# Second attention and feed-forward in one block, by token tiles

### Which function is being tuned?

```python
# one core: x (256, 256), ctx (256, 256); 16 heads of 16 in both cross attentions
x = x + xattn(layernorm(x), ctx, ctx, wq, wk, wv, wo)      # first cross attention
x = x + stack(layernorm(x))    # six layers, each: local attention (16 heads of 64), then a gated feed-forward
x = x + xattn(layernorm(x), ctx, ctx, Wq, Wk, Wv, Wo)      # second cross attention
z = layernorm(x)
w_gate, w_up, w_down = (w.astype(f32) / 127 for w in (w_gate, w_up, w_down))   # int32, hidden width 768
x = x + (silu(z @ w_gate.T) * (z @ w_up.T)) @ w_down.T
```

### Which lines change?

The second attention's context side (turn, keys, values, stacking of the keys) and tile 0's query side are issued in the last two half-steps of the stack, with buffers that the stack's weights have left. The rest of the second attention and the feed-forward are one block, which goes through sixteen items (tile, pair of heads) instead of eight pairs of both tiles, with tile 1's query side and tile 0's output projection and feed-forward in between. The feed-forward weights are one float32 tensor instead of a high and a low fp32r tensor, and its matmuls are single float32 matmuls of 128 columns (256 in the down projection). The 18 idle matmuls of the last half-step stay where they are; those of the second attention and feed-forward blocks are gone, but for four ahead of the first scores. The written orders of all five engines in the stack's twelve half-steps are new as well.

```diff
-PE_ORDER = chain("""wo.0.2 qk.1.1 weigh.1.2 turn.2.2 qk.2.1 weigh.2.2 turn.3.2 wo.1.2 tr.0.1 weigh.3.2 wo.2.2 wo.3.2 qk.3.1
-    tr.1.1 v.0.1 scores.0.1 tr.2.1 v.1.1 xnt.0.2 scores.1.1 hidden.0.2 hidden.1.2 hidden.2.2 tr.3.1 w2.0.2
-    turn.0.1 scores.2.1 xt.0.0 weigh.0.1 turn.1.1 scores.3.1 qk.0.0""")
...
+PE_ORDER = chain("""scores.3.2 turn.1.2 qk.0.1 qk.1.1 wo.0.2 weigh.1.2 turn.2.2 qk.2.1 weigh.2.2 turn.3.2 wo.1.2 tr.0.1
+    weigh.3.2 wo.2.2 wo.3.2 qk.3.1 tr.1.1 v.0.1 scores.0.1 tr.2.1 v.1.1 xnt.0.2 scores.1.1 hidden.0.2
+    hidden.1.2 hidden.2.2 tr.3.1 turn.0.1 w2.0.2 scores.2.1 xt.0.0 weigh.0.1""")
...
+X_ORDERS = ({
...
+}, {
+    "PE": jobs("""scores.0 scores.1 zt.0 scores.2 turn.0 scores.3 q.0 turn.1 scores.4 turn.2 weigh.0 scores.5 turn.3
+        qst.0 scores.6 scores.7 turn.4 turn.5 weigh.1 scores.8 qst.1 turn.6 scores.9 turn.7 scores.10 weigh.2
+        turn.8 scores.11 turn.9 scores.12 weigh.3 scores.13 turn.10 wo.0 turn.11 scores.14 turn.12 scores.15
+        weigh.4 turn.13 fzt.0 weigh.5 gate.0 turn.14 weigh.6 turn.15 up.0 weigh.7 rest.0 wo.1 down.0 fzt.1
+        up.1 gate.1 rest.1 down.1"""),
...
+    "ACT": jobs("""exp.0 exp.1 zt.0 exp.2 move.0 exp.3 exp.4 q_parts.0 exp.5 move.2 outputs.0 qst.0 exp.6 exp.7 move.4
+        outputs.1 qst.1 exp.8 exp.9 move.6 outputs.2 exp.10 move.8 exp.11 outputs.3 exp.12 move.10 exp.13
+        exp.14 outputs.4 move.12 exp.15 fzt.0 outputs.5 silu.0 outputs.6 move.14 outputs.7 silu.1 fzt.1
+        silu.2 silu.3"""),
+    "POOL": jobs("""q_dev.0 normalise.0 normalise.1 normalise.2 normalise.3 side.0 normalise.4 normalise.5 side.1
+        normalise.6 normalise.7 side.2 normalise.8 normalise.9 side.3 side.4 normalise.10 side.5 normalise.11
+        normalise.12 side.6 normalise.13 f_dev.0 side.7 normalise.14 side.8 normalise.15 f_dev.1"""),
+}, {
...
+}, {
+    "PE": jobs("""scores.3.10 qk.0.11 qk.1.11 turn.1.10 wo.0.10 qk.2.11 turn.2.10 weigh.1.10 tr.0.11 turn.3.10
+        weigh.2.10 wo.1.10 weigh.3.10 wo.2.10 wo.3.10 qk.3.11 tr.1.11 v.0.11 scores.0.11 tr.2.11 v.1.11
+        ct.0.0 xnt.0.10 scores.1.11 hidden.0.10 hidden.1.10 hidden.2.10 ck.0.0 w2.0.10 tr.3.11 turn.0.11
+        scores.2.11 weigh.0.11 kst.0.0 turn.1.11 scores.3.11 wo.0.11 cv.0.0 weigh.1.11 turn.2.11 kst.1.0
+        wo.1.11 weigh.2.11 turn.3.11 wo.2.11 weigh.3.11 kst.2.0 wo.3.11 zt.0.0 kst.3.0 q.0.0 qst.0.0 xnt.0.11
+        qst.1.0 hidden.0.11 hidden.1.11 hidden.2.11 w2.0.11"""),
...
+def stack_program(engine, order):
+
+    tail = X_ORDERS[2][engine]
+    known = set(tail)
+    return [job for job in half_steps(order) if job not in known] + tail
...
+class QuerySide:
...
+    def project(self, pe, out):
+        pe.wait_ge(self.ztl_ready, 1)
+        for k in range(KD):
+            pe.matmul(out[:, 0:DIM], self.zh[:, k, :], self.w_h[:, k, :], start=k == 0, stop=False)
+            pe.matmul(out[:, 0:DIM], self.zh[:, k, :], self.w_l[:, k, :], start=False, stop=False)
+            mm = pe.matmul(out[:, 0:DIM], self.zl[:, k, :], self.w_h[:, k, :], start=False, stop=k == KD - 1)
+        mm.then_inc(self.q_done, 1)
...
+        def project_context(out, at, signal):
+
+            pe.wait_ge(ctl_ready, 1)
+            pe.wait_ge(w_ready, later_unit(DEPTH, X_SLOTS - 1) + 1)
+            cols = slice(at * DIM, (at + 1) * DIM)
+            w_h, w_l = (w[:, 0:KD * XW].rearrange("p (k c) -> p k c", k=KD) for w in second.x_w)
+            for t in range(TILES):
+                for k in range(KD):
+                    tokens = slice(t * P, (t + 1) * P)
+                    rows = out[:, t * DIM:(t + 1) * DIM]
+                    pe.matmul(rows, second.ch[:, k, tokens], w_h[:, k, cols], start=k == 0, stop=False)
+                    pe.matmul(rows, second.ch[:, k, tokens], w_l[:, k, cols], start=False, stop=False)
+                    mm = pe.matmul(rows, second.cl[:, k, tokens], w_h[:, k, cols], start=False, stop=k == KD - 1)
+            mm.then_inc(signal, 1)
...
+def second_phase(nc, ctx, x_sum, y, ident, idle, second, d_ffn_w, d_out, out_stored):
...
+            columns = {"gate": [(0, f) for f in range(4)], "up": [(1, f) for f in range(4)],
+                       "rest": [(w, f) for w in range(2) for f in (4, 5)]}[what]
+            for j, (which, f) in enumerate(columns):
+                for k in range(KD):
+                    at = (which * KD + k) * HID + f * P
+                    mm = pe.matmul(out[:, j * P:(j + 1) * P], wd[:, at:at + P], fzt[:, t, k, :], start=k == 0,
+                                   stop=k == KD - 1)
+            mm.then_inc({"gate": gate_done, "up": up_done, "rest": rest_done}[what], 1)
...
+            elif use == "wo":
+                pe.wait_ge(otl_ready, XQ * (idx + 1))
+                cols = slice(idx * P, (idx + 1) * P)
+                for r in range(XQ):
+                    pe.matmul(out[:, 0:DIM], oth[:, r, cols], wo_h[:, r, :], start=r == 0, stop=False)
+                    pe.matmul(out[:, 0:DIM], oth[:, r, cols], wo_l[:, r, :], start=False, stop=False)
+                    mm = pe.matmul(out[:, 0:DIM], otl[:, r, cols], wo_h[:, r, :], start=False, stop=r == XQ - 1)
+                mm.then_inc(wo_done, 1)
...
+        def scores(i):
+            t, g = i // XPAIRS, i % XPAIRS
+            if i == 0:
+                keep_warm(pe, ps_pt[0][:], idle, 4)
+            if t:
+                pe.wait_ge(query.st_moved, g // 4 + 1)
+            queries = q_stacked if t else second.q_stacked
+            for h in range(2):
+                wait_ring("scores", i, h)
+                rows = slice(HALF * h, HALF * h + HALF)
+                pe.matmul(ring_bank("scores", i, h)[:, 0:SEQ], queries[rows, g, :], second.k_stacked[rows, g, :], start=True,
+                          stop=True).then_inc(sim_done, 1)
+
...
+        def exponentials(i):
+            for h in range(2):
+                act.wait_ge(max_ready, 2 * i + h + 1)
+                if i >= 2:
+                    act.wait_ge(pt_done, i - 1)
+                sc.activation(probs[:, i % 2, h, :], ring_bank("scores", i, h)[:, 0:SEQ], ACT.Exp, bias=nmax[:, i, h:h + 1],
+                              accum_out=rsum[:, i, h:h + 1]).then_inc(exp_done, 1)
...
+        def normalise(i):
+            pool.wait_ge(rinv_ready, i + 1)
+            part = probs[:, i % 2]
+            gp.tensor_tensor(part, part, rinv[:, i, :].unsqueeze(2).broadcast_to([P, 2, SEQ]), ALU.mult).then_inc(normed, 1)
+
+        def scale_weights(u):
+            cols = slice(512 * u, 512 * (u + 1))
+            pool.wait_ge(ints_in[u // (FFN_UNITS // 3)], 16)
+            gp.tensor_scalar(wd[:, cols], ints[:, cols], 1.0, 1.0 / 127.0, ALU.mult, ALU.mult).then_inc(wd_ready, 1)
...
+            sp.dma_start(ints[:, cols], d_ffn_w[:, cols]).then_inc(ints_in[i], 16)
+        for t in range(TILES):
+            sp.wait_ge(out_ready, t + 1)
+            sp.dma_start(d_out[t * P:(t + 1) * P, :], out_tile[:, t, :]).then_inc(out_stored, 16)
+        sp.wait_ge(out_stored, 16 * TILES)
...
-def ffn_phase(nc, ctx, y, ident, idle, d_out, wd_h, wd_l, out_stored):
...
-        def split3(out, lhs_h, lhs_l, rhs_h, rhs_l, start, stop, **kw):
-
-            pe.matmul(out, lhs_h, rhs_h, start=start, stop=False, **kw)
-            pe.matmul(out, lhs_h, rhs_l, start=False, stop=False, **kw)
-            return pe.matmul(out, lhs_l, rhs_h, start=False, stop=stop, **kw)
-
...
+        raw, c_q = kept("raw", [P, RAW_SLOTS, UNIT]), kept("second_q", [P, DIM])
+        second = SecondAttention(wh, wl, raw, c_q, slots(0, X_SLOTS))
         with nc.cleanup_on_exit(), ExitStack() as ctx:
-            stack_phase(nc, ctx, y, ident, idle, (rope_base, mask, prm, qks), (wh, wl), d_stack_w, d_c_w, d_b2)
-        c_at = (DEPTH * QKV_UNITS) % UNIT_SLOTS
-        assert c_at == 0
-        wd_h, wd_l = slots(X_SLOTS, UNIT_SLOTS - X_SLOTS)
+            stack_phase(nc, ctx, x_sum, y, c_rows, ident, idle, (rope_base, mask, prm, qks), (wh, wl), second, d_stack_w, d_c_w, d_b2,
+                        d_c_bias)
+        assert (DEPTH * QKV_UNITS) % UNIT_SLOTS == 0
         with nc.cleanup_on_exit(), ExitStack() as ctx:
-            ints = ctx.enter_context(nc.sbuf_tensor("ffn_ints", [P, 512 * FFN_UNITS], mybir.dt.int32))
-            attend_phase(nc, ctx, x_sum, y, c_rows, ident, idle, slots(c_at, X_SLOTS), d_c_bias, False, {"consts": ()},
-                         FfnSide(ints, wd_h, wd_l, d_ffn_w))
-        with nc.cleanup_on_exit(), ExitStack() as ctx:
-            ffn_phase(nc, ctx, y, ident, idle, d_out, wd_h, wd_l, out_stored)
+            second_phase(nc, ctx, x_sum, y, ident, idle, second, d_ffn_w, d_out, out_stored)
```

More of the change, by code:

```diff
@@ L46 @@
 HALVES = TILES * DEPTH
+XHEADS = 16
+XDH = DIM // XHEADS
+XPAIRS = XHEADS // 2
+XW = 3 * DIM
+XQ = XHEADS // 4
+HID = 768
+HT = HID // P
+FFN_UNITS = 3 * KD * HID // 512
+XROWS = P // 4
+W_UNITS = KD * XW // 512
+XUNITS = (KD * XW + XQ * DIM) // 512
+X_BANK_USES = ("st", "v", "zt", "ct", "q", "k", "wo")
+SECOND_BANK_USES = ("zt", "q", "qst", "wo", "fzt")
```

(139 more changed lines are left out.)

532 lines of the change are left out of this document (399 added, 133 removed).

### Where does the old version spend its time?

One profiled execution on the slowest core, in us unless ns is written; L12 is line 12 of the kernel. 1 busy time (PEld: TensorE's weight loads), 2 busy tenths in 40 slices (PEclk: granted clock), 3 DMA queues, 4 the chain that ended last, 5 costly groups with the idle time before them and its releaser, 6 DMA issues. The chain is left out here.

```text
span 546.7 us, 11069 instructions; the slowest of 8 cores (539.0 to 546.7 us)
## 1 busy us (share of the span) xinstructions
PE 498.3 (91%) x3708; PEld 380.1 (70%) x3723; DVE 356.1 (65%) x1100; ACT 358.2 (66%) x961; POOL 310.9 (57%) x353
## 2 busy tenths in 40 slices
PE   6997798999999999999999999999899988789687
PEld 2665465777777878777787877777687766556466
DVE  2676664769768686868768686867758622476633
ACT  3397037688786968698686978778576961158512
POOL 1087375876747686686847785574756621218600
PEclk8999999999999999999999999999989988999999
DMA  8600091112451024612443024512223000400000
GB/s 239 221 1 2 6 302 60 45 38 79 159 194 63 22 63 154 212 45 78 160 139 119 2 81 156 213 44 78 96 100 139 6 2 6 180 32 1 1 2 19
DMA packets 13760, 48.66 MB, mean 89 GB/s; under 512 B 1940, under 2 KB 5384, under 8 KB 12168
## 3 DMA queue, kind: packets, MB, share of 16 engines
q1 hardware_dynamic: 13704, 47.96, 26.1%
HBM read 46.91 MB, written 0.26 MB: 86 GB/s over the span
## 5 line engine op out<-in xcount | busy, mean ns | idle before, releaser
L635 ACT ACTIVATE probs<-probs,nbias,rn 128x128 f32<-128x128 f32 x192 | 92.6, 486 | 8.2 <-DVE nbias L472 7.9
L725 POOL TENSOR_TENSOR probs<-probs,rinv 128x512 f32<-128x512 f32 x48 | 50.3, 1048 | 76.9 <-DVE rinv L478 76.9
L720 POOL TENSOR_TENSOR rn<-ssc,minus_half 128x8 f32<-128x8 f32 x48 | 85.5, 1780 | 4.0
L378 PE MATMUL ps_mm<-xnT,w 128*128 128x128 f32 (+1 forms) x528 | 64.9, 285 | 4.2 <-DVE xnT L509 4.2
L378 PEld LDWEIGHTS ps_mm<-xnT,w 128*128 128x128 f32 (+1 forms) x528 | 63.0, 198 | 6.5 <-issue 6.5
L710 POOL TENSOR_TENSOR qk_tok<-qk_tok,rot_tmp 128x512 f32<-128x512 f32 x48 | 61.4, 1280 | 8.9 <-DVE rot_tmp L441 8.9
L265 PE MATMUL ps_mm<-wh,xth 128*128 128x512 f32 x144 | 66.2, 460 | 0.0
L603 ACT ACTIVATE squares<-ps_mm 128x512 f32<-128x512 f32 x48 | 28.6, 597 | 50.3 <-PE ps_mm L267 50.3
L267 PE MATMUL ps_mm<-wh,xtl 128*128 128x512 f32 x144 | 57.0, 396 | 0.0
L266 PE MATMUL ps_mm<-wl,xth 128*128 128x512 f32 x144 | 56.9, 395 | 0.0
L466 DVE CUSTOM_DVE_ANT_0 probs<-ps_sim,mask 128x128 f32<-128x128 f32 x192 | 44.2, 286 | 17.7 <-PE ps_sim L281 13.9
(11 more groups left out here) (248 smaller groups left out, 1145.8 us busy)
## 6 DMA issues: line engine op xcount, KB each, us to landing
raw<-in_stack_w SPq DMA_DIRECT2D x30, 512.0 KB, 5.4
w<-in_stack_w SPq DMA_DIRECT2D x6, 1408.0 KB, 10.2
wo<-in_stack_w SPq DMA_DIRECT2D x6, 1024.0 KB, 6.3
w<-in_stack_w SPq DMA_DIRECT2D x6, 768.0 KB, 6.0
first_raw<-in_stack_w SPq DMA_DIRECT2D x6, 512.0 KB, 12.8
ffn_ints<-in_ffn_w SPq DMA_DIRECT2D x3, 768.0 KB, 6.7
raw<-in_c_w SPq DMA_DIRECT2D x3, 512.0 KB, 6.7
a_raw_w<-in_a_w SPq DMA_DIRECT2D x1, 768.0 KB, 8.4
```

The source lines that it names most:

```text
L378: mm = pe.matmul(out[0:width, j * P:(j + 1) * P], w1[:, k, f, 0:width], xnT[:, k, :], start=k == 0, stop=k == KD - 1)
L635: mm = sc.activation(probs[:, qd, c, :], probs[:, qd, c, :], ACT.Exp, bias=nbias[:, qd, c:c + 1], scale=rn[:, s % 2, 0, 4 * qd + c:4 * qd ...
L720: gp.tensor_tensor(rn[:, s % 2, which, heads], ssc[:, s % 2, which, heads], minus_half[:], ALU.pow).then_inc(rn_ready[which], 1)
L725: gp.tensor_tensor(probs[:, qd], probs[:, qd], rinv[:, qd, :].unsqueeze(2).broadcast_to([P, 4, P]), ALU.mult).then_inc(normed, 1)
```

### How fast was the old version?

| what | value |
| --- | --- |
| time, median of 3 runs | 548.3 us (545.23 to 549.66) |
| profiled execution, its own time | 548.48 us |
| its span, slowest core | 546.7 us |
| busy TensorE / VectorE / ScalarE / GpSimd | 498.3 / 356.1 / 358.2 / 310.9 us |
| stack ends (last w2 sum into y) | about 468.9 us |
| first maxima of the second attention | 486.58 us |
| last feed-forward sum | 542.91 us |

### What did the forecast say?

The prediction took TensorE to bound the stack and chains of small steps the rest. Front 14 us gained, stack 6 lost, heads 1.5 lost, tail 12 gained: 18.5 us, so 530 us, between 520 and 541.

### Did it help?

Run time went down by 3.1%.

| | before | after |
| --- | --- | --- |
| time, median | 548.2 us (4 runs) | 530.4 us (529.83 to 531.71, 4 runs) |
| ratio | | 0.9691, 95% interval 0.966 to 0.9722 |
| span of the profiled execution, slowest core | 546.7 us | 528.8 us |
| busy TensorE / VectorE / ScalarE / GpSimd, slowest core | 498.3 / 356.1 / 358.2 / 310.9 us | 484.2 / 354.5 / 356.2 / 312.1 us |

The change makes the kernel 3.1% faster. The forecast was 530 us, between 520 and 541. In some executions the cores of one die have a lower granted clock throughout and take longer; ratios and mean spans leave such executions out, and stretches are then read from the other cores only.

A forecast was written before the change was run, and what follows sets the result against it.

The forecast's parts named there:

- Leaving the stack, chains of small steps set the end, in four stretches: Behind the stack: 17.0 us before the second attention's first scores, 32.4 heads, 6.4 output projection, 22.0 feed-forward with store.
- 14 us gained by the front, with 3 us staying: Before the second attention's first scores: nearly all of 17.0 us goes; about 3 us stay for boundary and four idle matmuls.
- The stack ends 6 us later: Stack's last half-steps: about 7 us of TensorE work enters, partly into idle time; query chain and 3.83 us idle matmuls delay.
- The heads lose 1.5 us: Second attention's heads, handled one tile at a time: same exponentials and a four-engine loop, 34 us where there were 32.4.
- its way to the other side: New order costs 1.5 us in each of twelve half-steps, attention at lower clock half its time: near 556 us.
- Tile 0's feed-forward fills TensorE's gaps: In the heads: tile 0's feed-forward goes into TensorE's gaps; no separate size given, heads expected at 34 us.
- The tail gains 12 us and takes 16: From the last split outputs: 28.4 us becomes one tile's tail without splits, about 16 us, so 12 us gained.
- the price of a float32 matmul: In the tail: 0.154 us each, from the stack's 44 in 6.77 us, so 3.7 us for 24 matmuls.
- The sum of 18.5 us: Whole kernel: net 8 us from front and stack, minus 1.5 for heads, plus 12 for the tail.

### Why the prediction came out right, and which of its terms were off

The main cause of the measured outcome, 548.2 to 530.4 us, is that two serial stretches behind the stack of layers were cut, mostly by overlap and not by less work. The front of the second attention (from the stack's end to the first maxima) went from 17.7 to 3.5 us, as its context side and tile 0's queries are made within the stack. The tail (from the last split output of the heads to the last feed-forward sum) went from 24.7 to 14.9 us, as only tile 1 is left for most of it. The feed-forward's matmuls even grew, from about 12.7 us (108 split ones at 0.118 us) to 16.7 us (8.4 us a tile).

With the context side and tile 0's queries alone put back into the last block, the front took 14.9 us and the kernel 538.7 us. So this move is worth 8.3 us net, and the rest of the change the other 10. With tile 0's feed-forward alone moved behind the heads the kernel took 538.2 us. The tail was 20.8 us at full clock, 5.9 more, and the piece ahead of it 2.1 us shorter, so this overlap is worth 3.8 us net at full clock, 4.6 us in the mean; the rest of the 7.8 us isn't explained by it, as the stack's end came 2.1 us later with the same program. What is left of the tail's gain, 3.9 us at full clock, no run took apart: between the kernels before and after, the 2.0 us between the two blocks are gone, normalising the rows of one tile instead of two takes 0.95 us less, and turning them without a split 1.0 us less. The new orders of the stack's half-steps, put alone into the kernel before, gave 546.4 us, a ratio of 0.9979 with an interval that holds 1, and so they are not the cause.

Point by point, each step as the prediction had it:

- **Leaving the stack, chains of small steps set the end, in four stretches.** Right: they shrank and grew by themselves, and their mean changes (-14.2 for the front, +3.8 for the heads, -9.8 for the tail, -0.2 for the store, with +1.9 for the stack) add up to -18.5 us.
- **14 us gained by the front, with 3 us staying.** Right: 14.2 gained, 3.5 stay. 11.4 of it is the move of the context side and tile 0's queries; 2.8 stayed gone when these were put back, with tile 1's queries among the heads.
- **The stack ends 6 us later.** The mechanism was right and the size was not: 1.9 us. The turn of the last normalised rows did come later, behind tile 0's query side and 4.05 us of idle matmuls that stand behind it; from the last attention sum to the scaling of the turned rows 8.8 us where there were 5.2, so 3.6 us more and not 6. Two things were left out. The context work in the two last half-steps cost nothing that shows: the last attention sum came at 447.7 us on average where it had come at 447.9. And 1.6 us of what was late came back: the half-step's 44 records of hidden matmuls ran at full clock, 5.14 us instead of 6.77. TensorE had waited 0.48 us ahead of them; in the kernel before it had waited 1.27 us for the normalised rows and 0.91 us more for the turned ones, and was at a mean clock of 0.90 from 452.3 us to the stack's end. That the shorter waits kept the clock up is likely but not shown: with the waits of the kernel before, four of eight cores kept it too when only the stack's orders were new, and two of eight when the front was put back. Without the 18 idle matmuls the kernel took 528.3 us: the path got 2.9 us shorter up to the turned rows and lost 1.1 of it to the clock behind.
- **The heads lose 1.5 us.** Too little: 3.8 us in the mean (3.5 up to the last maxima and 0.3 behind). On a core like most, the stretch from the first to the last maxima went from 23.8 to 27.6 us. 1.5 us of that is TensorE's clock, which the prediction named only in its way to the other side: it fell to 0.88 in the stretch on seven cores, while the one core that kept it at 1.00 took 26.1 us. The other 2.3 us, from 23.8 to these 26.1, are not settled. Tile 1's query side and the smaller items, 16 instead of eight, both stand open: without that query side the clock was 0.55 for the first 13 us and the stretch took 28.5 us. Idle matmuls ahead of the scores bring nothing: 16 more of them held the clock and made the stretch 30.0 us instead of 26.1.
- **Tile 0's feed-forward fills TensorE's gaps.** Partly. None of it stands between the first and last scores. 16 of its 24 gate and up matmuls, 3.7 us, stand before the last split output, and without them that piece went from 8.8 to 6.7 us: 1.6 us of them were in gaps and 2.1 us were not. The other eight stand ahead of tile 1's output projection, which started 1.0 us after its last input was there, and 0.15 us after it with the feed-forward moved.
- **The tail gains 12 us and takes 16.** The mechanism was right, the size 2 us too good: 10.0 us gained, 17.7 us with the store (14.9 and 2.8 on the slowest core). The term that was mis-sized most is the price of a float32 matmul. The prediction took the 44 records of the last half-step for 44 matmuls at 0.154 us each and gave 24 of them 3.7 us. But the program issues 22 there, and each stands as two records, 0.308 us a matmul, partly at the lower clock. At full clock the 24 of gate and up stood as 48 records and took 5.60 us, 0.233 us each, and the six of the down projection 2.76 us instead of 1.5. The output projection took 2.7 us instead of 2, with the 1.0 us of waiting behind tile 0's matmuls in it. Against that, sum, statistics and turn took 3.5 us instead of 4, sum and store 3.3 instead of 3.5, and the products, given 1 us, were not on the path: the down projection's matmuls began right behind those of gate and up.
- **The sum of 18.5 us.** The stretches of the profiled executions add up to 18.5 us too, and the time fell by 17.8 us, but that the forecast came so near is luck. Its errors cancel: 4.1 us too dark for the stack, 2.3 too bright for the heads, 2.0 too bright for the tail. The range, 520 to 541, was wide enough for each of them alone.

The page "FP8 and Floating Point Precision" of the Trainium skill, section TensorE Precision Notes, says that a true float32 matmul takes 4 passes through the array. This case's trace agrees. A split fp32r matmul of 256 columns started every 0.118 us in the kernel before's feed-forward, so one pass of 128 columns is 0.059 us, and the 0.233 us of a float32 matmul of 128 columns are four of them. By the same count the three split products of 128 columns would be 0.177 us if they kept that rate, an estimate that no run here tried. What the whole float32 weights bought instead is the absence of splits on VectorE and ScalarE: the hidden values are no longer cut in two before the down projection.

### What carries over to other kernels?

When a stage with short serial steps follows one in which an engine is saturated, look for what it computes from inputs that were there all along, and from the half of the state that is ready first: here this gave a net 8 us, with 1.5 us of it paid in the busy stage. Count the program's matmuls against the trace's records before pricing one by dividing, since float32 matmuls stood as two records here. And move idle matmuls together with the gap that they filled: left behind, they cost 2.9 us of path and gave 1.1 back, and put ahead of the scores in the loop over the heads they cost 4 us to save 1.5.

### What did the runs show of the hardware?

- The same run of matmuls came at either level of the clock. The 44 records of hidden matmuls took 5.14 us at full clock (9.8 us from the turned rows to the stack's end, on all eight cores) with 0.48 us of waiting ahead of them; with waits of 1.27 and 0.91 us ahead, 6.77 us (11.4 us at a clock of 0.85, on all eight cores). But these waits did not decide it alone: with the stack's new orders put into the kernel before both lengths occurred in one execution of one program, 9.8 us on four cores and 11.4 on four.
- Less work did not make the heads shorter: with tile 1's query side left out, the clock was 0.55 for 13 us and the stretch took 28.5 us instead of 27.6 on four cores, and 31.9 us at a clock of 0.57 on two.
- A float32 matmul stood as two records. Writing 128 columns it took 0.233 us, writing 256 columns 0.46 us; a split fp32r matmul of 256 columns took 0.118 us.
- An idle matmul of 512 bf16 columns costs 0.25 us where the loop waits on TensorE (3.9 us for 16), hardly more than the 0.225 us at which the 18 of the last half-step followed each other (4.05 us for 18).
